# One fp32 pick matmul in place of three bf16 ones in a convolution, Mamba and mixture-of-experts kernel

## The chip, the cores and the metric

The kernel runs on one core of a Trainium2 chip. The metric is the device time of one execution in microseconds (us); the median of several executions counts. TensorE (PE) does matmuls, VectorE (DVE), ScalarE (ACT) and GpSimd (POOL) work elementwise, SyncE (SP) issues DMAs. Each engine runs its own list in order, and semaphores tie the lists together.

## The reference

Eight images of 56 by 56 pixels and 64 channels pass three stages: 32 parallel bottleneck paths (1x1, 3x3, 1x1 convolution, batch norm, ReLU), a Mamba block that is scanned forwards and backwards over all 3136 tokens of the image, and a mixture of 8 experts with top-2 routing. What matters here is the scan:

```python
dt = jax.nn.softplus(dbc[..., :DT_RANK] @ dt_proj_w.T + dt_proj_b)
A = -jnp.exp(A_log)
dA = jnp.exp(dt[..., None] * A)
dBu = dt[..., None] * Bm[:, :, None, :] * xs[..., None]
_, hs = jax.lax.associative_scan(combine, (dA, dBu), axis=1)
y = jnp.einsum('blds,bls->bld', hs, Cm) + xs * Dvec
```

`xs` is called u in the kernel. There are 128 inner channels and 16 states, so 2048 recurrences per direction.

## The kernel before

An image is cut into 7 chunks of 448 tokens. A step k is one chunk in one direction, so an image has 14 steps; a step has 16 slots, one for each scan group of 8 channels times 16 states on 128 partitions. 224 slots make an image, 8 images 1792. In one pass over an image's slots the kernel scans that image, does the experts of the image before (`de`) and the convolutions of the one after (`nxt`), so that all three stages share the engines. `conv_at`, `tokens_at` and `expert_at` say in which slot a chunk of the other two stages has its turn: the convolutions stand in about the first hundred slots, the experts from slot 104 on. The order on each engine is written out slot by slot.

A slot n of the scan goes like this. PE's `pick_du(n)` (L644) spreads dt*u of the group's 8 channels over 128 partitions: a matmul with a 0/1 matrix `pick[:, i, :]` into one of three PSUM banks. DVE multiplies the bank by B (`bb`, L983) and scans it (L989, `tensor_tensor_scan`) with the decays that ACT made (`dtb`, L824). POOL multiplies the states by C (L1209, `hc`), and PE's `gather_y` (L656) sums four groups at a time. `pick_du(n)` waits until scan n-3 is done (`h_ok`), and in the first slot of a step until POOL has dt*u ready (`dx_ok`).

0/1 weights and three bf16 parts give fp32 exactness: POOL's `part` makes dt*u (L1239) in slot 4 of the step before, and in slots 5 and 6 what is left of it after its top 16 bits, twice (L1243). `top` reads the upper 16 bits of each fp32 as bf16, so the picks read every second 16-bit word of `dux`, and `duz` is the third part.

Between two picks PE does the other stages' jobs in program order: `ring_job` (L708 the experts' first layer, L691 the third convolution, L702 z, L719, L713), `misc_job` (L729, L731, L735, L736, L740, L744, L748), `fold_z` (L768) and `down` (L781). Jobs marked "act" are taken by ACT (L868 the GELU, L879 u), "dve" by DVE (L1014, L1126). The fp32 matmuls of these jobs show in the profile as two matmul records each.

Of the kernel before, what the change touches and what calls it, by code (L numbers as in the profile page):

```python
# [20 lines left out]
CH = ROWS * WW  # L21
# [63 lines left out]
def build(nc, T):  # L85
    ctx = ExitStack()
    with ctx:
        def sb(name, shape, dt=F32):
            return ctx.enter_context(nc.sbuf_tensor(name, shape, dt))
# [11 lines left out]
        quad_mask = sb("quad_mask", [96, 8])  # L101
        four_mask = sb("four_mask", [96, 4])
        rank8 = sb("rank8", [TT, EX])
        pick = sb("pick", [128, DS, 128], BF16)
        gather = sb("gather", [128, 56])
        half_pow = sb("half_pow", [128, 82])
        w1 = sb("w1", [C, 128])
# [33 lines left out]
        u = sb("u", [DI, 2, CH])  # L141
        zy = sb("zy", [DI, 2, CH])
        sp = sb("sp", [128, 3, CH])
        dux = sb("dux", [128, 2, 2, CH])
        duz = sb("duz", [128, 2, CH], BF16)
        dtb = [sb(f"dtb{j}", [128, 4, CH]) for j in range(4)]
        bb = sb("bb", [128, 2, CH])
        cb = sb("cb", [128, 2, CH])
# [270 lines left out]
        def rev(ap, d):  # L419
            return ap[:, ::-1] if d else ap  # L420

        def top(ap):
            return ap.bitcast(BF16)[:, 1::2]

        def emit(p, run, de, nxt, x_img=None, o_img=None):

            def first_half(k):
# [63 lines left out]
            with nc.Block() as block:  # L491
# [141 lines left out]
                def _(pe):  # L633
                    MM, TR = nc.tensor.matmul, nc.tensor.transpose

                    def pick_du(n):
                        k, i = n // DS, n % DS
                        if i == 0 and k:
                            pe.wait_ge(dx_ok, 3 * k)
                        if n >= 3:  # L640
                            pe.wait_ge(h_ok, n - 2)
                        for a in range(3):
                            part = duz[:, k % 2, :] if a == 2 else top(dux[:, k % 2, a, :])
                            last = MM(ps[BU[n % 3]][:, 0:CH], pick[:, i, :], part, start=(a == 0), stop=(a == 2))  # L644
                        last.then_inc(bu_ps, 1)

                    def gather_y(b):
                        k, j = b // 4, b % 4
# [166 lines left out]
                def _(act):  # L815
# [66 lines left out]
                    def soft_in(kk):  # L882
                        act.wait_ge(m_ps, misc_made("dt", kk))
                        if n2(kk - 1) >= 0:
                            act.wait_ge(dt_out, 16 * (n2(kk - 1) + 1))
                            act.wait_ge(dx_ok, 3 * n2(kk - 1) + 1)
                        A.activation(sp[:, 1, :], ps[MB][:, 0:CH], ACT.Relu, bias=dvec[kk % 2][:, 1:2])
                        A.activation(sp[:, 0, :], ps[MB][:, 0:CH], ACT.Abs, bias=dvec[kk % 2][:, 1:2]).then_inc(m_act, 1)
                        act.wait_ge(m_act, by_act("dt", kk))
                        A.activation(sp[:, 0, :], sp[:, 0, :], ACT.Exp, scale=-1.0).then_inc(dt_e, 1)  # L890
                        act.wait_ge(dt_e, n1(kk) + 1)
                        A.activation(sp[:, 2, :], sp[:, 0, :], ACT.Ln, bias=1.0).then_inc(dt_l, 1)
# [305 lines left out]
                @block.gpsimd  # L1198
                def _(pool):
                    P_ = nc.gpsimd  # L1200

                    def by_c(n):
                        k, i = n // DS, n % DS
                        pool.wait_ge(h_ok, n + 1)
                        if i == 0 and k:
                            pool.wait_ge(m_act, by_act("cc", k))
                        if n >= 8 and n % 4 == 0:
                            pool.wait_ge(y_acc, (n - 8) // 4 + 1)
                        P_.tensor_tensor(hc[:, n % 8, :], hs[:, n % RH, :], cb[:, k % 2, :], ALU.mult).then_inc(hc_ok, 1)  # L1209

                    def keep_states(n):
                        k, i = n // DS, n % DS
                        at = 0 if k % 2 else CH - 1
                        P_.tensor_copy(state[:, k % 2, i - 1:i + 1], hs[:, n % RH - 1:n % RH + 1, at]).then_inc(st_ok, 1)

                    def soft_le(kk):
                        if n1(kk) >= 0:
                            pool.wait_ge(dt_l, n1(kk) + 1)
                        P_.tensor_tensor(sp[:, 2, :], sp[:, 2, :], sp[:, 0, :], ALU.add).then_inc(sp_ch, 1)

                    def soft_ym(kk):
                        pool.wait_ge(sp_ch, 3 * n2(kk) + 1)
                        P_.tensor_scalar(sp[:, 0, :], sp[:, 0, :], 1.0, -1.0, ALU.add, ALU.add).then_inc(sp_ch, 1)

                    def soft_log(kk):
                        pool.wait_ge(sp_ch, 3 * n2(kk) + 2)
                        P_.tensor_tensor(sp[:, 2, :], sp[:, 2, :], sp[:, 0, :], ALU.subtract).then_inc(sp_ch, 1)

                    def soft_dt(kk):
                        pool.wait_ge(sp_ch, 3 * n2(kk) + 3)  # L1230
                        P_.tensor_tensor(sp[:, 1, :], sp[:, 2, :], sp[:, 1, :], ALU.add).then_inc(dt_ok, 1)

                    def part(kk, a):
                        x = dux[:, kk % 2]
                        if a == 0:
                            pool.wait_ge(dt_ok, n2(kk) + 1)
                            if run and kk >= 2:
                                pool.wait_ge(bu_ps, DS * (kk - 1))
                            P_.tensor_tensor(x[:, 0, :], sp[:, 1, :], u[:, kk % 2, :], ALU.mult).then_inc(dx_ok, 1)  # L1239
                        else:  # L1240
                            pool.wait_ge(dx_ok, 3 * n2(kk) + a)
                            out = x[:, 1, :] if a == 1 else duz[:, kk % 2, :]
                            P_.tensor_tensor(out, x[:, a - 1, :], top(x[:, a - 1, :]), ALU.subtract).then_inc(dx_ok, 1)  # L1243

                    def remainder(c, a):
                        if a == 1:
                            pool.wait_ge(r_act, taken("second", c))
                        else:
                            pool.wait_ge(h2_mid, 2 * c + 1)
                        P_.tensor_tensor(h2[:, c % 2, :], h2[:, c % 2, :], h2p[:, c % 2, a - 1, :], ALU.subtract)\  # L1250
                            .then_inc(h2_r, 1)

                    def power(q, asked, done, c):
                        pool.wait_ge(asked, c + 1)
                        P_.tensor_tensor(q[:, 1].rearrange("p a k -> p (a k)"), q[:, 0].rearrange("p a k -> p (a k)"),  # L1255
                                         half_pow[0:TT, 0:2 * KT], ALU.pow).then_inc(done, 1)

                    def add_pair(P):
                        c, i = P // PAIRS, P % PAIRS
                        pool.wait_ge(ye_dve, P + 1)  # L1260
                        if i > 1:
                            pool.wait_ge(ye_sum, (PAIRS - 1) * c + i - 1)
                        P_.tensor_tensor(yw[:, c % 2, :], yw[:, c % 2, :], yw[:, 2 + i % 2, :], ALU.add).then_inc(ye_sum, 1)  # L1263

                    for n in range(SLOTS):
                        k, i = n // DS, n % DS
                        if run and n < G:
                            by_c(n)
                            if i % 2 == 1:
                                keep_states(n)  # L1270
                        if k < STEPS and second_half(k):
                            if i == 0:
                                soft_le(k + 1)
                            if i == 1:
                                soft_ym(k + 1)
                            if i == 2:
                                soft_log(k + 1)
                            if i == 3:
                                soft_dt(k + 1)
                            if i in (4, 5, 6):  # L1280
                                part(k + 1, i - 4)
                        if nxt:
                            for c in chunk_at(n, lambda c: conv_at(c) - 10):
                                remainder(c, 1)
                            for c in chunk_at(n, lambda c: conv_at(c) - 8):
                                remainder(c, 2)
                            for c in chunk_at(n, lambda c: conv_at(c) + 16):
                                power(pw, pw_req, pw_done, c)
                        if de:
                            for c in chunk_at(n, lambda c: tokens_at(c) + 2):  # L1290
                                power(pwd, pd_req, pd_done, c)
                            for i in range(1, PAIRS):
                                for c in chunk_at(n, lambda c: expert_at(c) + SUM_AT[i]):
                                    add_pair(c * PAIRS + i)
# [88 lines left out]
```

## Time and profile before

| | |
|---|---|
| median of 3 runs | 6195.65 us (6192.53 to 6197.56) |
| profiled execution | 6191.58 us, its span 6189.8 us |
| mean granted TensorE clock | 0.879 of full speed |
| DVE, PE, POOL, ACT busy | 80%, 75%, 58%, 54% of the span |

Busy time is the union of an engine's instructions. PE's matmuls are pipelined, so that one record reaches into the next; how long a matmul occupies PE is read from start to start in the timeline. The granted clock is 1 at 2.4 GHz and 0.5 at 1.2 GHz, the only two levels that stand in this trace; 0.879 is a mean over both.

### The profile page before, as it was taken

Reading aid. Unit: us, or ns where it says so; the run is one execution under the profiler, and the core shown is the slowest. Engines: PE = TensorE matmul, PEld = TensorE weight load, DVE = VectorE, ACT = ScalarE, POOL = GpSimd, SP = SyncE. Lnnn points to the kernel's source line nnn. Section 1 sums busy time; section 2 is a strip of 40 time slices with the busy share of each in tenths; the row PEclk is TensorE's granted clock in tenths of the full one; section 3 lists DMA queues with packets and bytes.
Section 4 is the critical chain, followed back from the end, with each engine's and each line's share of the span. In section 5 each row is a group of like instructions: output and inputs, shape, how many; then the busy total and the mean of one; then the engine's idle time right before and its main releaser. Section 6 shows DMA issues by size and latency. Waiting matters only on the chain. (4 is left out here: it accounts for less than half of the span.)

```text
span 6189.8 us, 73173 instructions
## 1 busy us (share of the span) xinstructions
PE 4617.9 (75%) x22102; PEld 1965.8 (32%) x22102; DVE 4981.5 (80%) x7813; ACT 3360.1 (54%) x5452; POOL 3568.2 (58%) x3873
## 2 busy tenths in 40 slices
PE   3677767787777786777877778677777778777778
PEld 1333223333233332333323333233333333322323
DVE  2368977899688996889868998689976899899974
ACT  1354445466554665546655466455665456555657
POOL 1156875555655666656665566555665556686641
PEclk9688988889888998989988899888998889988989
DMA  3365556433463335633356333653336533453320
GB/s 77 88 150 136 126 134 154 108 77 79 117 155 93 81 82 125 151 85 79 85 135 146 80 77 90 144 135 76 80 92 146 130 77 76 108 128 82 77 46 6
DMA packets 261972, 636.55 MB, mean 103 GB/s; under 512 B 104500, under 2 KB 176180, under 8 KB 261428
## 3 DMA queue, kind: packets, MB, share of 16 engines
q1 hardware_dynamic: 261556, 631.64, 43.5%
q8 instruction: 183, 3.00, 0.2%
q14 instruction: 233, 1.91, 0.1%
HBM read 547.47 MB, written 84.07 MB: 102 GB/s over the span
## 5 line engine op out<-in xcount | busy, mean ns | idle before, releaser
L1209 POOL TENSOR_TENSOR hc<-hs,cb 128x448 f32<-128x448 f32 x1792 | 2061.1, 1151 | 2142.8 <-DVE hs L989 1947.6
L989 DVE TENSOR_TENSOR_SCAN hs<-dtb,state,ps 128x448 f32<-128x448 f32 x1792 | 2055.1, 1147 | 243.0 <-DVE ps L983 4.9
L644 PE MATMUL ps<-dux,pick 128*128 128x448 bf16 x3584 | 1106.6, 392 | 468.6 <-DVE hs L989 401.3
L983 DVE TENSOR_TENSOR ps<-ps,bb 128x448 f32<-128x448 f32 x1792 | 1113.3, 621 | 235.1 <-PE ps L644 218.6
L824 ACT ACTIVATE dtb<-dtb,decay 128x448 f32<-128x448 f32 x1792 | 1097.4, 657 | 278.7 <-DMA dtb<-dt_scratch 275.3
L868 ACT ACTIVATE h<-ps,be 128x448 f32<-128x448 f32 x896 | 537.7, 634 | 468.4 <-PE ps L708 467.1
L644 PE MATMUL ps<-duz,pick 128*128 128x448 bf16 x1792 | 683.1, 381 | 0.0
L644 PEld LDWEIGHTS ps<-dux,pick 128*128 128x128 bf16 x3584 | 290.4, 102 | 1102.9 <-DVE hs L989 654.1
L708 PE MATMUL ps<-work,we1s 128*128 128x448 bf16 x2688 | 610.2, 365 | 24.4 <-ACT h L868 24.4
L691 PE MATMUL ps<-h,w 96*128 96x448 bf16 x896 | 334.5, 402 | 353.5 <-DVE acc L1014 149.2
L781 PE MATMUL ps<-h,we 128*64 128x448 f32 x1792 | 438.7, 614 | 145.8 <-DVE work L1126 141.7
L856 ACT ACTIVATE rz<-ps,bnb 128x448 f32<-128x448 f32 x448 | 282.2, 630 | 389.9 <-PE ps L768 200.9
L656 PE MATMUL ps<-hc,gather 128*32 128x448 f32 x3584 | 483.3, 615 | 12.0 <-POOL hc L1209 11.4
L1014 DVE SCALAR_TENSOR_TENSOR acc<-ps,nb,acc 128x448 f32<-128x448 f32 x392 | 262.6, 670 | 165.9 <-PE ps L691 165.2
L708 PEld LDWEIGHTS ps<-work,we1s 128*128 128x128 bf16 x2688 | 256.5, 101 | 309.1 <-ACT h L868 75.3
L768 PE MATMUL ps<-ident,rz 128*112 128x128 f32 x1792 | 333.2, 318 | 0.0
L768 PEld LDWEIGHTS ps<-ident,rz 128*112 128x112 f32 x1792 | 252.9, 156 | 148.1 <-issue 97.7
L691 PEld LDWEIGHTS ps<-h,w 96*128 96x128 bf16 x896 | 91.6, 104 | 608.3 <-DVE acc L1014 216.3
L1263 POOL TENSOR_TENSOR work<-work 128x448 f32<-128x448 f32 x168 | 191.0, 1137 | 133.1 <-DVE work L1126 133.1
L644 PEld LDWEIGHTS ps<-duz,pick 128*128 128x128 bf16 x1792 | 184.9, 103 | 214.9 <-issue 58.6
L912 ACT ACTIVATE work<-ps 128x448 bf16<-128x448 f32 x56 | 30.5, 545 | 402.5 <-PE ps L744 402.2
L781 PEld LDWEIGHTS ps<-h,we 128*64 128x64 f32 x1792 | 127.3, 148 | 343.3 <-issue 230.7
(187 smaller groups left out, 7109.7 us busy)
## 6 DMA issues: line engine op xcount, KB each, us to landing
dtb<-dt_scratch SPq DMA_DIRECT2D x448, 896.0 KB, 6.5
work<-h_scratch SPq DMA_DIRECT2D x168, 290.0 KB, 4.7
xw<-xn_scratch SPq DMA_DIRECT2D x112, 227.0 KB, 4.7
dt_scratch<-sp SPq DMA_DIRECT2D x112, 224.0 KB, 1.9
h_scratch<-h2p SPq DMA_DIRECT2D x168, 112.0 KB
h<-h_scratch SPq DMA_DIRECT2D x56, 336.0 KB, 4.1
h_scratch<-h1s SPq DMA_DIRECT2D x56, 232.0 KB, 2.3
h<-h_scratch SPq DMA_DIRECT2D x56, 224.0 KB, 4.7
```

The lines of the kernel that those rows point to most:

```text
L644: last = MM(ps[BU[n % 3]][:, 0:CH], pick[:, i, :], part, start=(a == 0), stop=(a == 2))
L656: last = MM(ps[YB][32 * q:32 * q + 32, 0:CH], gather[:, 24 - 8 * j:56 - 8 * j], hc[:, (4 * b + q) % 8, :], start=False, stop=(j == 3), ski ...
L691: last = MM(out[:, 0:CH], w3[:, j // 2, 2 * (j % 2):2 * (j % 2) + 2, :].rearrange("p a b -> p (a b)"), h3v[:, c % 2, j // 2, :], start=Tru ...
L708: last = MM(out[:, 0:CH], we1s[i][:, m, :], tok_parts[:, c % 2, i // 2, :], start=(i == 0), stop=(i == 2))
L768: last = MM(ps[AB][0:TT, j * 128:(j + 1) * 128], src[:, j * TT:(j + 1) * TT], ident[:, :], is_transpose=True, start=(m == 0 and j == 0), s ...
L781: last = MM(ps[AB][C * i:C * i + C, 0:CH], we2[:, ORDER[g % MT], :], hg[:, g % 8, :], start=(g % 4 < 2), stop=(g % 4 >= 2))
L824: A.activation(a, a, ACT.Exp, scale=decay[k % 2][:, i:i + 1]).then_inc(a_ok, 1)
L856: last = A.activation(rz[:, (c * n + m) % 4, :], out[:, 0:CH], ACT.Relu, bias=bnb[:, 2 + j:3 + j])
L868: last = A.activation(hg[:, of % 8, :], out[:, 0:CH], ACT.Gelu, bias=be1[:, m:m + 1])
L983: V.tensor_tensor(bank, bank, bb[:, k % 2, :], ALU.mult).then_inc(bu_ok, 1)
L989: V.tensor_tensor_scan(rev(hs[:, n % RH, :], d), rev(dtb[i // 4][:, i % 4, :], d), rev(bank, d), state[:, d, i:i + 1], ALU.mult, ALU.add). ...
L1209: P_.tensor_tensor(hc[:, n % 8, :], hs[:, n % RH, :], cb[:, k % 2, :], ALU.mult).then_inc(hc_ok, 1)
```

## The change

`pick` becomes fp32, each pick is one fp32 matmul, and POOL makes only dt*u (`weigh_u`); the two subtractions and the third part are gone. The waits on `dx_ok` count one instead of three.

```diff
-        pick = sb("pick", [128, DS, 128], BF16)
+        pick = sb("pick", [128, DS, 128])
...
-        dux = sb("dux", [128, 2, 2, CH])
-        duz = sb("duz", [128, 2, CH], BF16)
+        dux = sb("dux", [128, 2, CH])
...
                     def pick_du(n):
                         k, i = n // DS, n % DS
                         if i == 0 and k:
-                            pe.wait_ge(dx_ok, 3 * k)
+                            pe.wait_ge(dx_ok, k)
                         if n >= 3:
                             pe.wait_ge(h_ok, n - 2)
-                        for a in range(3):
-                            part = duz[:, k % 2, :] if a == 2 else top(dux[:, k % 2, a, :])
-                            last = MM(ps[BU[n % 3]][:, 0:CH], pick[:, i, :], part, start=(a == 0), stop=(a == 2))
-                        last.then_inc(bu_ps, 1)
+                        MM(ps[BU[n % 3]][:, 0:CH], pick[:, i, :], dux[:, k % 2, :], start=True, stop=True)\
+                            .then_inc(bu_ps, 1)
...
-                            act.wait_ge(dx_ok, 3 * n2(kk - 1) + 1)
+                            act.wait_ge(dx_ok, n2(kk - 1) + 1)
...
-                    def part(kk, a):
-                        x = dux[:, kk % 2]
-                        if a == 0:
-                            pool.wait_ge(dt_ok, n2(kk) + 1)
-                            if run and kk >= 2:
-                                pool.wait_ge(bu_ps, DS * (kk - 1))
-                            P_.tensor_tensor(x[:, 0, :], sp[:, 1, :], u[:, kk % 2, :], ALU.mult).then_inc(dx_ok, 1)
-                        else:
-                            pool.wait_ge(dx_ok, 3 * n2(kk) + a)
-                            out = x[:, 1, :] if a == 1 else duz[:, kk % 2, :]
-                            P_.tensor_tensor(out, x[:, a - 1, :], top(x[:, a - 1, :]), ALU.subtract).then_inc(dx_ok, 1)
+                    def weigh_u(kk):
+                        pool.wait_ge(dt_ok, n2(kk) + 1)
+                        if run and kk >= 2:
+                            pool.wait_ge(bu_ps, DS * (kk - 1))
+                        P_.tensor_tensor(dux[:, kk % 2, :], sp[:, 1, :], u[:, kk % 2, :], ALU.mult).then_inc(dx_ok, 1)
...
-                            if i in (4, 5, 6):
-                                part(k + 1, i - 4)
+                            if i == 4:
+                                weigh_u(k + 1)
```

On PE, slots 8 to 10 of a step in the experts' stage stood like this before (one program matmul is one unit of "x"; L644 is the pick, L708 the experts' first layer, L652 and L656 the skip and the gather of y):

```order
L644 MATMUL ps<-dux,pick 128x448 x2
L644 MATMUL ps<-duz,pick 128x448
L708 MATMUL ps<-work,we1s 128x448 x6
L644 MATMUL ps<-dux,pick 128x448 x2
L644 MATMUL ps<-duz,pick 128x448
L708 MATMUL ps<-work,we1s 128x448 x6
L652 MATMUL ps<-u,skip 128x448
L656 MATMUL ps<-hc,gather 32x448 x4
L644 MATMUL ps<-dux,pick 128x448 x2
L644 MATMUL ps<-duz,pick 128x448
```

and of the change, where the lines behind the shorter text are six lower (L638 is the pick, L702, L646 and L650 the three others):

```order
L638 MATMUL ps<-dux,pick 128x448
L702 MATMUL ps<-work,we1s 128x448 x6
L638 MATMUL ps<-dux,pick 128x448
L702 MATMUL ps<-work,we1s 128x448 x6
L646 MATMUL ps<-u,skip 128x448
L650 MATMUL ps<-hc,gather 32x448 x4
L638 MATMUL ps<-dux,pick 128x448
```

Three bf16 matmuls have become one fp32 matmul in the same place, and nothing else on PE has moved.

On POOL, slots 4 to 6 of a step stood like this before (L1209 is the product with C, L1231 the last instruction of the softplus, L1214 a copy of two states):

```order
L1231 TENSOR_TENSOR sp<-sp 128x448
L1209 TENSOR_TENSOR hc<-hs,cb 128x448
L1239 TENSOR_TENSOR dux<-sp,u 128x448
L1209 TENSOR_TENSOR hc<-hs,cb 128x448
L1214 COPY state<-hs 128x2
L1243 TENSOR_TENSOR dux<-dux 128x448
L1209 TENSOR_TENSOR hc<-hs,cb 128x448
L1243 TENSOR_TENSOR duz<-dux 128x448
L1209 TENSOR_TENSOR hc<-hs,cb 128x448
```

and of the change (L1225, L1203, L1231 and L1208 in that order of first sight):

```order
L1225 TENSOR_TENSOR sp<-sp 128x448
L1203 TENSOR_TENSOR hc<-hs,cb 128x448
L1231 TENSOR_TENSOR dux<-sp,u 128x448
L1203 TENSOR_TENSOR hc<-hs,cb 128x448
L1208 COPY state<-hs 128x2
L1203 TENSOR_TENSOR hc<-hs,cb 128x448 x2
```

The two subtractions are gone, and the products with C close up.

## Rows read from the trace of the kernel before

**Rows 1.** The page: span, and each engine's busy time

```profile
span 6189.8 us, 73173 instructions
PE 4617.9 (75%) x22102; PEld 1965.8 (32%) x22102; DVE 4981.5 (80%) x7813; ACT 3360.1 (54%) x5452; POOL 3568.2 (58%) x3873
```

**Rows 2.** Groups of instructions on DVE: busy, mean ns | idle before, releaser

```profile
L989 DVE TENSOR_TENSOR_SCAN hs<-dtb,state,ps 128x448 f32<-128x448 f32 x1792 | 2055.1, 1147 | 243.0 <-DVE ps L983 4.9 <-POOL hc L1209 2.0 <-ACT dtb L824 1.0
L983 DVE TENSOR_TENSOR ps<-ps,bb 128x448 f32<-128x448 f32 x1792 | 1113.3, 621 | 235.1 <-PE ps L644 218.6
...
L1094 DVE TENSOR_TENSOR lg<-rank,l 112x32 f32<-112x32 f32 x112 | 85.3, 761 | 3.9
L1089 DVE TENSOR_TENSOR lg<-lg,l 112x32 f32<-112x32 f32 x112 | 79.9, 713 | 3.9
```

**Rows 3.** Line L644: before it PE idled until; who waited for it

```profile
  DVE hs L989: 1055.4, 811
...
  DVE ps L983: 218.6, 135
```

**Rows 4.** Timeline of PE in the experts' stage: start us, us, what

```profile
2853.01 3.26 PE L781 MATMUL ps<-h,we 128*64 128x448 f32 x8 [1.62 <-DVE work L1126]
2856.20 0.82 PE L644 MATMUL ps<-dux,pick 128*128 128x448 bf16 x2
...
2858.17 0.56 PE L644 MATMUL ps<-dux,pick 128*128 128x448 bf16 x2
...
2859.89 0.91 PE L652 MATMUL ps<-u,skip 128*128 128x448 f32 x2
...
2867.01 1.02 PE L702 MATMUL ps<-xw,wz 64*128 64x448 f32 x2 [0.16 <-ACT h L868]
...
2868.85 0.57 PE L644 MATMUL ps<-dux,pick 128*128 128x448 bf16 x2
...
2869.45 0.91 PE L735 MATMUL ps<-xw,wx 128*128 128x448 f32 x2
2870.20 0.92 PE L736 MATMUL ps<-xw,wx 128*128 128x448 f32 x2
```

**Rows 5.** Timeline of ACT behind that stretch

```profile
2871.15 0.63 ACT L879 ACTIVATE u<-ps,dvec 128x448 f32<-128x448 f32 x1 [1.76 <-PE ps L736]
```

**Rows 6.** Timeline of PE in the convolutions' stage

```profile
1776.96 0.36 PE L691 MATMUL ps<-h,w 96*128 96x448 bf16 x1 [1.81 <-ACT h2p L848]
...
1782.63 0.56 PE L644 MATMUL ps<-dux,pick 128*128 128x448 bf16 x2
...
1783.22 0.91 PE L740 MATMUL ps<-u,wdt 128*128 128x448 f32 x2
```

**Rows 7.** Timeline of PE at the lower clock

```profile
2702.22 0.95 PE L644 MATMUL ps<-dux,pick 128*128 128x448 bf16 x2
...
2703.34 1.70 PE L740 MATMUL ps<-u,wdt 128*128 128x448 f32 x2
2704.83 0.58 PE L691 MATMUL ps<-h,w 96*128 96x448 bf16 x1
```

**Rows 8.** Groups of weight loads by shape: busy, mean ns

```profile
L644 PEld LDWEIGHTS ps<-dux,pick 128*128 128x128 bf16 x3584 | 290.4, 102 | 1102.9 <-DVE hs L989 654.1 <-issue 368.7
L740 PEld LDWEIGHTS ps<-u,wdt 128*128 128x128 f32 x224 | 47.0, 213 | 42.4 <-issue 28.9 <-ACT u L879 4.3
```

**Rows 9.** Groups of POOL by shape

```profile
L1243 POOL TENSOR_TENSOR duz<-dux 128x448 bf16<-128x448 f32 x112 | 106.1, 948 | 0.1
L1243 POOL TENSOR_TENSOR dux<-dux 128x448 f32<-128x448 f32 x112 | 105.7, 943 | 0.1
```

**Rows 10.** Timeline of DVE, where POOL works at 2865.27 to 2866.40

```profile
2865.49 0.96 DVE L1089 TENSOR_TENSOR lg<-lg,l 112x32 f32<-112x32 f32 x1
2866.48 0.19 DVE L1090 TENSOR_TENSOR lg<-lg,rank 112x32 f32<-112x32 f32 x1
```

**Rows 11.** Stretches: length, busy PE, PEld, DVE, ACT, POOL, granted clock

```profile
1900.00:2000.00 100.00, 64.84 (x283) 31.77 (x283) 90.55 (x159) 36.56 (x61) 53.01 (x55) 0.78 0.36 84
2100.00:2200.00 100.00, 83.81 (x402) 33.35 (x401) 90.74 (x151) 67.88 (x111) 60.38 (x65) 0.92 0.33 77
```

More of the change, by code:

```diff
@@ L420, in rev @@
             return ap[:, ::-1] if d else ap
-        def top(ap):
-            return ap.bitcast(BF16)[:, 1::2]
         def emit(p, run, de, nxt, x_img=None, o_img=None):
```

## The prediction

> **What bounds the kernel now.** I looked at the page's busy line first. DVE is busy 80% of the span and PE 75%, and no engine is full [rows 1]. So the end is set by a chain that changes engines, and a mean share does not tell what a longer matmul costs.
>
> The groups of DVE come next. Multiply and scan take 0.62 + 1.15 us in each of 1792 slots, 3168 us in all, about half of the span; DVE waits directly for a pick for only 218.6 us [rows 2]. The view of the pick's line says the same from the other side: 135 times DVE stood waiting for a pick, and 811 times PE stood idle before a pick until a scan had freed its bank [rows 3]. In those 811 slots PE has time to spare. In the other 981 the pick stood in a queue behind other PE work, and whether its length counts depends on what waits at the end of that queue.
>
> Then the timeline, to see who waits at the end. In the experts' stage PE starts at 2853.01, released by DVE, and runs without a gap over 0.2 us until its matmul of 2870.20 is done [rows 4]. ACT stood waiting 1.76 us for exactly that matmul, to make u and then, in order behind it, the decays that the scans need [rows 5]. Five picks lie in this run (2856.20, 2858.17, 2861.63, 2864.96, 2868.85; the two not in the rows are like the others). A step takes 6189.8 / 112 = 55 us; the chain's other 37 us there belong to DVE and ACT. In the convolutions' stage a run of the same kind begins at 1776.96 released by ACT and ends in the matmul of dt at 1783.22 [rows 6]; three picks lie in it, and one more in the run before it. So of 16 picks 5 and 4 are on the chain that sets the pace: 4.5/16 x 1792 = 504 picks. This is the number on which all hangs, and it is read from two steps of 112.
>
> **The change part by part.**
>
> A pick at full clock. Three bf16 matmuls take 1782.63 to 1783.22, 0.59 us from start to start [rows 6]. An fp32 matmul of the same size (128 rows, 128 columns, 448 wide) takes 2869.45 to 2870.20, 0.75 us [rows 4]. That is +0.16. An fp32 matmul has two records and two loads of weights. Where it comes directly behind a matmul on the whole array the second load is hidden and the pair lasts 0.91 (L652); behind a switch of the array's shape it lasts 1.02 (L702) [rows 4], +0.11 more. Of the nine picks on the chain four come behind the gather, the transposes or the down projection in such a switch, so 4/9 x 0.11 = 0.05 on the mean. At full clock a pick on the chain costs +0.21.
>
> A pick at half clock: 2702.22 to 2703.34 is 1.12 for three bf16, 2703.34 to 2704.83 is 1.49 for the fp32 matmul [rows 7], +0.37.
>
> The mean granted clock of 0.879 means that 2 x 0.121 = 24% of the time is at half. Mean price 0.76 x 0.21 + 0.24 x 0.37 = 0.25 us. On the chain: 504 x 0.25 = **+126 us**. The other 1288 picks grow too, but 811 of them have PE's idle time as cover; if that cover is gone, they cost as much each.
>
> The load of fp32 weights takes 213 ns here, against 102 for bf16 [rows 8]; that is where the 0.11 behind a switch comes from. The Trainium skill (TensorE: Matmul & The Clock Gate, LDWEIGHTS) gives a load as columns over 1.2 GHz whatever the type, an estimate of 107 ns for 128 columns. By it the second load would hide nearly everywhere, the 0.05 would drop out, and the sum would be 107 instead of 126. The row decides for 213.
>
> POOL. Two subtractions of 0.95 us in each of 112 steps go, 212 us of 3568 [rows 9, 1]. POOL itself holds nobody: the scan's wait for it is 2.0 us [rows 2]. But POOL's instructions hold small DVE ones: L1089 took 0.96 us while POOL worked and L1090, of the same shape, 0.19 right after [rows 10]. The subtractions are 6% of POOL's work. The two groups of this kind in the rows have means of 0.76 and 0.71 us over 224 instructions [rows 2], so 224 x 0.55 = 123 us of DVE's time were held; for the other small ones I take as much again, 250 in all. 6% of it is 15, and about half of that lies on the chain: **-8 us**. Bounds: 0, if the products that close up hold DVE instead, and -30, if each of the 112 steps gives back about 0.27 us. The picks' data are ready two slots earlier, in slot 4 instead of 6, nine slots before anybody needs them; that is worth nothing.
>
> The clock. PE will be busier, and a busier PE has been granted more: 64.84 us busy in a stretch of 100 went with 0.78, 83.81 with 0.92 [rows 11], 0.0074 per us. The change adds about 1792 x 0.2 = 360 us, 5.8 in 100, which by that slope would give +0.04. I do not take it whole, since part of the slope is the reverse, work that arrives bunched, and the longer run thins PE's work again; a third of it, 0.013, turns 11% of the time at half clock into full. PE holds about a third of the chain (18 of 55 us in the step read), some 2000 us, 24% of them at half clock, 490 us; 11% of these at double speed save 27. **-27 us**; bounds 0 and, by the whole slope, -80.
>
> The waits change in their numbers only, no DMA changes, and the matrix is built once before the first image: nothing.
>
> **The sum.** 126 - 8 - 27 = +91 on the profiled execution's 6191.6, so 6283. Its median stands 4 us above it: 6287, and I say **6285 us**, 1.4% slower. Bounds on the chain's part: only the 135 picks that DVE stood waiting for give 135 x 0.25 = 34; all 981 without idle time before them give 245.
>
> **The rivals.**
>
> *More of PE's queue counts (0.20).* In the bursts a slot of PE (pick and six matmuls) takes 1.97 us, 2856.20 to 2858.17 [rows 4], against 1.77 on DVE [rows 2]. If picks behind which today a DVE path of nearly the same length runs all come to count, it is 245 - 8 - 27 = +210: 6405, in general 6330 to 6410. For it: PE and DVE are both near full in that stretch. Against: the 1.97 holds a stretch at half clock, and 811 picks surely have cover.
>
> *Hidden (0.11).* Only the directly awaited picks count: 34 - 8 - 27 = 0, about 6195. For it: DVE is busiest, and waits for picks just 135 times. Against: the 1.76 us that ACT waited behind the run [rows 5] is a wait for picks that no row books under their line.
>
> *Faster, by the clock (0.07).* If the added work keeps PE from falling to half clock altogether more often than the slope says, the chain's PE part shrinks: with the granted clock at 0.95 the half share falls from 24% to 10%, and 14/24 of 490 us at double speed save 143, so 126 - 8 - 143 = -25: 6170. It decides once the clock passes 0.94. Against: the slope, taken whole, gives 0.92. The Trainium skill (TensorE: Matmul & The Clock Gate, Why this matters for your kernels) says to avoid idle gaps between matmuls, since the clock falls behind them; by that rule a pick that fills more of a gap helps, and the trace agrees in sign [rows 11], but the gaps here are waits for scans that 0.16 us does not fill.
>
> That the change does not do what it says would mean an fp32 matmul of another form than the kernel's others. The order of the changed kernel has one such matmul per pick, as the other fp32 ones stand in it; I give it nothing of its own.
>
> **How the numbers follow.** My forecast has 0.62, its own range 6240 to 6330. With 0.20 above, 0.11 at no change and 0.07 below, the range of 8 in 10 leaves out the two low cases and the top of the high one: 6210 to 6370. A measurement of this kernel tells about 0.2% (12 us) from no change. Slower: 0.62 + 0.20 + 0.03 of the hidden case = 0.85. Same: 0.06. Faster: 0.07 + 0.02 of the hidden case = 0.09.
>
> **What would show it.** In the changed kernel's profile: 3584 fp32 records under L638, a pick 0.75 us from start to start at full clock and 0.86 behind the gather; POOL busy some 210 us less; DVE's busy time nearly unchanged and its idle time up by about 90; the granted clock near 0.89. The PE run from the down projection to the matmul of u should be about 1.2 us longer, and ACT's wait at its end should be longer by as much. I am wrong if the pick takes another time than 0.75, if the clock moves past 0.92, or if DVE's idle time grows by less than 40 or more than 150.

## The result

| | before | changed |
|---|---|---|
| median | 6194.09 us (4 runs) | 6273.61 us (4 runs, 6259.40 to 6279.64) |
| profiled execution, span | 6191.58, 6189.8 us | 6271.75, 6270.0 us |
| mean granted clock | 0.879 | 0.891 |

The ratio is 1.0125, 95% interval 1.0107 to 1.0143: slower by 78 us (66 to 89); the two medians lie 80 apart. Forecast was 6285 and slower by 91. Further down, too, an effect in us is the ratio applied to the kernel before on the same chip, and can differ from the difference of the medians by some us.

The page of the changed kernel:

```profile
span 6270.0 us, 69365 instructions
...
PE 4953.6 (79%) x20310; PEld 2097.9 (33%) x20310; DVE 4962.5 (79%) x7813; ACT 3359.8 (54%) x5452; POOL 3368.6 (54%) x3649
```

Against [rows 1] PE is busy 336 us more, POOL 200 us less, and DVE 19 us less. DVE's idle time was 6189.8 - 4981.5 = 1208 us and is 6270.0 - 4962.5 = 1308: the whole loss is time in which DVE stands still, 99 us more of it.

The groups (busy, mean ns | idle before, releaser) and the view of the pick's line say whom it waits for:

```profile
L638 PE MATMUL ps<-dux,pick 128*128 128x448 f32 x3584 | 1882.2, 616 | 377.6 <-DVE hs L983 308.6
L977 DVE TENSOR_TENSOR ps<-ps,bb 128x448 f32<-128x448 f32 x1792 | 1113.1, 621 | 338.8 <-PE ps L638 328.3
```

```profile
  DVE hs L983: 885.1, 727
...
  DVE ps L977: 328.3, 249
```

DVE stood waiting for a pick 249 times and 328 us, against 135 times and 218.6 us in [rows 2, 3]; PE stood idle for a scan before 727 picks, against 811. So on balance 84 picks lost their cover.

The run of PE that [rows 4] showed, in the same step of the changed kernel (start us, us, what):

```profile
2890.80 3.26 PE L775 MATMUL ps<-h,we 128*64 128x448 f32 x8 [1.61 <-DVE work L1120]
2893.99 1.02 PE L638 MATMUL ps<-dux,pick 128*128 128x448 f32 x2
2894.84 1.30 PE L702 MATMUL ps<-work,we1s 128*128 128x448 bf16 x6
2895.98 0.92 PE L638 MATMUL ps<-dux,pick 128*128 128x448 f32 x2
2896.73 1.30 PE L702 MATMUL ps<-work,we1s 128*128 128x448 bf16 x6
...
2899.60 1.02 PE L638 MATMUL ps<-dux,pick 128*128 128x448 f32 x2
...
2903.19 1.02 PE L638 MATMUL ps<-dux,pick 128*128 128x448 f32 x2
...
2907.34 1.02 PE L638 MATMUL ps<-dux,pick 128*128 128x448 f32 x2
2908.19 0.91 PE L729 MATMUL ps<-xw,wx 128*128 128x448 f32 x2
2908.94 0.92 PE L730 MATMUL ps<-xw,wx 128*128 128x448 f32 x2
```

and ACT behind it:

```profile
2907.33 0.54 ACT L857 ACTIVATE zy<-ps 128x448 f32<-128x448 f32 x1
2909.90 0.63 ACT L873 ACTIVATE u<-ps,dvec 128x448 f32<-128x448 f32 x1 [2.03 <-PE ps L730]
```

Behind a matmul on the whole array the pick takes 2895.98 to 2896.73, 0.75 us; behind the gather or the down projection it takes 0.85 (2893.99 to 2894.84, 2907.34 to 2908.19) and lasts 1.02 in place of 0.92. The prediction, from other fp32 matmuls in [rows 4], had 0.75 and 0.86. From the run's start to its last matmul it is 18.14 us, against 17.19 in [rows 4]: +0.95, five picks' worth. ACT waits 2.03 us behind it, against 1.76 in [rows 5]: 0.27 more, and not the whole growth of the run, as the prediction said. In the kernel before ACT's instruction ahead of that wait was this one:

```profile
2868.84 0.54 ACT L863 ACTIVATE zy<-ps 128x448 f32<-128x448 f32 x1
```

It hangs on the same PE run, so that it ends 16.37 us behind the run's start before and 17.07 in the changed kernel, 0.70 later. u begins 18.14 us behind it before and 19.10 in the changed kernel. So ACT is held 0.96 us longer, all of the run's growth, but most of it shows in front of the wait.

### The profile page after: what moved, and what is told of

Its sections match the earlier page's. It is cut to its first block and busy times, and to the rows that moved or that the text cites. A ratio compares the mean times of both kernels' runs of the same rounds, so it can differ in the third digit from the quotient of the medians.

```text
span 6270.0 us, 69365 instructions
## 1 busy us (share of the span) xinstructions
PE 4953.6 (79%) x20310; PEld 2097.9 (33%) x20310; DVE 4962.5 (79%) x7813; ACT 3359.8 (54%) x5452; POOL 3368.6 (54%) x3649
## 5 line engine op out<-in xcount | busy, mean ns | idle before, releaser
L1203 POOL TENSOR_TENSOR hc<-hs,cb 128x448 f32<-128x448 f32 x1792 | 2057.8, 1149 | 2423.7 <-DVE hs L983 2166.9
L638 PE MATMUL ps<-dux,pick 128*128 128x448 f32 x3584 | 1882.2, 616 | 377.6 <-DVE hs L983 308.6
L638 PEld LDWEIGHTS ps<-dux,pick 128*128 128x128 f32 x3584 | 621.6, 205 | 1021.4 <-DVE hs L983 576.5
L702 PE MATMUL ps<-work,we1s 128*128 128x448 bf16 x2688 | 602.3, 362 | 7.8 <-ACT h L862 7.8
L650 PE MATMUL ps<-hc,gather 128*32 128x448 f32 x3584 | 462.2, 591 | 9.8 <-POOL hc L1203 9.8
L702 PEld LDWEIGHTS ps<-work,we1s 128*128 128x128 bf16 x2688 | 254.1, 100 | 372.4 <-issue 129.0
L873 ACT ACTIVATE u<-ps,dvec 128x448 f32<-128x448 f32 x112 | 70.9, 633 | 259.2 <-PE ps L730 259.2
```

Source lines behind the costliest of these rows:

```text
L638: MM(ps[BU[n % 3]][:, 0:CH], pick[:, i, :], dux[:, k % 2, :], start=True, stop=True)\
L650: last = MM(ps[YB][32 * q:32 * q + 32, 0:CH], gather[:, 24 - 8 * j:56 - 8 * j], hc[:, (4 * b + q) % 8, :], start=False, stop=(j == 3), ski ...
L702: last = MM(out[:, 0:CH], we1s[i][:, m, :], tok_parts[:, c % 2, i // 2, :], start=(i == 0), stop=(i == 2))
```

## The experiments

Theory of the path: a pick counts where it stands in an unbroken PE run for whose end ACT or DVE waits; some 504 of 1792 do, at 0.25 us each; the clock gives part of it back. Rivals: every queued pick counts alike; only the 135 directly awaited ones do; the fp32 form is what is slow; POOL's part decides. All runs below are compared with the kernel before on the same chip. The mean granted clock of the kernel before was 0.876 there, over 20 runs beside the first four experiments, and 0.8765 over 18 beside the next four.

**Which picks count.** Three kernels have the fp32 pick in some slots of each step only; together they cover all 16. To make room for both matrices, small tables of the setup share the memory of the states. In f32_cover ACT also waits for all three of POOL's instructions where it waited for the first; its trace shows no wait of ACT for them.

```diff
+        WIDE = (8, 9, 10, 11, 12)
...
+                        if i in WIDE:
+                            MM(ps[BU[n % 3]][:, 0:CH], pick32[:, WIDE.index(i), :], dux[:, k % 2, 0, :],
+                               start=True, stop=True).then_inc(bu_ps, 1)
+                            return
```

f32_runs, slots 8 to 12:

> The kernel before with the fp32 pick in slots 8 to 12 of each step only (5 of 16 picks); POOL still splits dt*u. Slots 8 to 12 are the five picks of the unbroken PE run in the experts' stage. Theory of the path (a pick counts where it stands in a PE run that somebody waits for): about 49 of an image's picks on the chain are in these slots, 392 in all, x 0.25 = 98, less 8 for the clock: +90 us against before, more than the whole change. Rival, every queued pick counts alike: 5/16 of 126 - 27 = +31. Rival, only directly awaited picks count: under +15.

f32_burst, `WIDE = (0, 1, 2, 3)`:

> The kernel before with the fp32 pick in slots 0 to 3 only (4 of 16); POOL still splits. In the experts' stage these slots have a burst of the experts' first layer too, but the chain was read as DVE's there. Theory of the path: about 10 picks of an image on the chain, 80 x 0.25 = 20, less 7 for the clock: +13 us. Rival, all alike: 4/16 of 99 = +25. Rival, PE and DVE are level in the bursts (a PE slot of pick and six matmuls 1.73 us, DVE 1.77), so that a longer pick makes PE the bound there: up to 7 steps x 4 x 8 x 0.16 = +36.

f32_cover, `WIDE = (4, 5, 6, 7, 13, 14, 15)`:

> The kernel before with the fp32 pick in the other seven slots, 4 to 7 and 13 to 15. POOL still makes both subtractions, but the third part goes to a scratch tile and the bf16 picks of the other slots read the second part twice, so the last bits of dt*u are lost there; the durations are the same. Theory of the path: some 32 picks on the chain, +8, less 12 for the clock: 0 us, between -12 and +12. Rival, all alike: 7/16 of 99 = +43. If the clock's gain is real, this is the kernel in which it should show nearly alone, with a granted clock above 0.879.

| | picks | ratio (interval) | us | mean clock of its runs |
|---|---|---|---|---|
| f32_runs | 560 | 1.0129 (1.0111 to 1.0147) | +80 | 0.875 |
| f32_burst | 448 | 1.0037 (1.0023 to 1.0051) | +23 | 0.876 |
| f32_cover | 784 | 1.0031 (1.0020 to 1.0042) | +19 | 0.881 |

5 of 16 picks cost as much as the whole change. Per pick that is 0.14 us in slots 8 to 12, 0.05 in the bursts of slots 0 to 3, and 0.024 in the seven others, where a pick is longer by at least 0.16 too. "All alike" (+31, +25, +43) is out: it misses the first by 49 us and the last by 24. "Only directly awaited" (under +15 for the first) is out. The theory of the path said +90, +13 and 0: the order is right, the first a tenth too high, and the other two carry 10 and 19 us more than thought. The last one's interval is +12 to +26 us, at and above the upper end of the -12 to +12 that the theory allowed, although its clock rose by 0.005 as expected. In the bursts the rival of level engines (+36) and the theory (+13) are each about as far off as the other; the measured +23 lies between.

**POOL's subtractions.** Without them and with bf16 picks:

```diff
-        pick = sb("pick", [128, DS, 128])
+        pick = sb("pick", [128, DS, 128], BF16)
...
+                        for a in range(3):
+                            last = MM(ps[BU[n % 3]][:, 0:CH], pick[:, i, :], top(dux[:, k % 2, :]), start=(a == 0), stop=(a == 2))
+                        last.then_inc(bu_ps, 1)
```

(shown against the changed kernel)

> The kernel before without POOL's two subtractions: three bf16 matmuls that all read the upper halves of dt*u, so that the picked values are wrong by a factor and the time of POOL's part stands alone. Theory: -8 us, DVE's busy time down by about 15. Rival, POOL's part is worth the upper bound: -30. Rival, the products that close up hold DVE instead: 0.

Measured: 1.0020 (1.0010 to 1.0031), +12 us, mean clock 0.873. And the changed kernel with the subtractions put back:

```diff
+                    def subtract(kk, a):
+                        pool.wait_ge(dx_ok, 3 * n2(kk) + a)
+                        x = dux[:, kk % 2, :] if a == 1 else dus[:, :]
+                        P_.tensor_tensor(dus[:, :], x, top(x), ALU.subtract).then_inc(dx_ok, 1)
```

> The changed kernel with POOL's two subtractions put back, into a scratch tile that nobody reads. The three kernels with the fp32 pick in some slots, all with the subtractions, gave +78, +20 and +17 us: +115 together, 36 more than the whole change. Theory A, the subtractions are what is between them: this kernel stands near 6195 + 115 = 6310. Theory B, POOL's part is worth about nothing (the kernel without the subtractions alone was 12 slower), and the parts do not add up because the clock rises only when all picks are long: this kernel stands at 6262 to 6285, with a granted clock near 0.89.

Measured: 1.0150 (1.0135 to 1.0165), +93 us, mean clock 0.889. Theory A's 6310 is out; theory B, 6262 to 6285, holds at its upper end (6285.33). Putting POOL's work back and taking it away are two measurements of one thing: its going changed the time by +12 us (6 to 19) beside bf16 picks and by 78 - 93 = -15 beside fp32 ones, with about 15 us of doubt. What it gives back on DVE is the same both times. DVE's busy time, 4981.5 in [rows 1], is 4975.1 without the subtractions, 6 less:

```profile
PE 4675.6 (75%) x22102; PEld 1985.5 (32%) x22102; DVE 4975.1 (80%) x7813; ACT 3359.1 (54%) x5452; POOL 3373.6 (54%) x3649
```

and beside fp32 picks it is 4969.1 with them and 4962.5 without, 7 less:

```profile
PE 4957.9 (79%) x20310; PEld 2096.4 (33%) x20310; DVE 4969.1 (79%) x7813; ACT 3361.1 (53%) x5452; POOL 3565.1 (57%) x3873
```

The prediction took 15. The other 12 of the 19 us that DVE's busy time fell in the changed kernel came with the fp32 picks.

The third matmul of no_split reads every second 16-bit word where the third part lay side by side before; at 0.198 against 0.188 us from start to start that is 504 x 0.01 = 5 us of the 12. The rest is open.

**Length or fp32 form.** The kernel before with four bf16 matmuls in a pick, and with two:

```diff
-                        for a in range(3):
-                            part = duz[:, k % 2, :] if a == 2 else top(dux[:, k % 2, a, :])
-                            last = MM(ps[BU[n % 3]][:, 0:CH], pick[:, i, :], part, start=(a == 0), stop=(a == 2))
+                        for a in range(4):
+                            part = duz[:, k % 2, :] if a >= 2 else top(dux[:, k % 2, a, :])
+                            last = MM(ps[BU[n % 3]][:, 0:CH], pick[:, i, :], part, start=(a == 0), stop=(a == 3))
```

> The kernel before with a fourth bf16 matmul in each pick that adds the third part once more (it changes the last bits of dt*u). It takes PE's array as long as the fp32 matmul, 4 x 0.19, but loads bf16 weights. Theory: +0.19 at full and +0.37 at half clock, mean 0.23, x 504 = 117, less 27 for the clock: +90 us. If the second load of fp32 weights behind a switch of the array's shape costs what was taken (0.05 on the mean), and the strided reads of the bf16 parts are the other difference, this kernel is near the changed one (+79). Rival: what is slow in the change is the fp32 form, not the length: under +40.

Measured: 1.0116 (1.0100 to 1.0132), +72 us, mean clock 0.893. So length alone makes nearly four fifths of what the fp32 pick with subtractions costs (+93), and what is left for the fp32 form is the 21 us between them (the two intervals nearly touch: 1.0132 and 1.0135). The extra load behind a switch, 504 x 0.05 = 25 us, was of that size. "The form is slow" is out.

> The kernel before with two bf16 matmuls in each pick, the third part left out of the picks (POOL still makes it). Theory of the path, the same picks at the same price with the other sign: 504 x 0.23 = -117, plus 27 for a lower clock: -90 us. Rival, next to PE's chain runs another one on DVE of nearly the same length, so that a shorter pick brings less than a longer one costs: -30 to -60.

Measured: 0.9978 (0.9963 to 0.9994), -13 us, mean clock 0.824. Neither theory had this. The rows of the page with the granted clock in 40 slices tell why, for two and for four bf16 matmuls in turn:

```profile
PEclk9688878788887888878888888888888878888879
```

```profile
PEclk9789989899898898989989899888998889998989
```

With two matmuls hardly a slice reaches 9 after the start. The clock fell by 0.052 for 0.19 us less per pick, and rose by only 0.016 for 0.19 us more.

The step of [rows 4] shows what that does. Its stretch of 54 us, with three matmuls in a pick and then with two, has (length, busy PE, PEld, DVE, ACT, POOL, clock):

```profile
2853.00:2907.00 54.00, 43.00 (x206) 17.31 (x207) 49.40 (x81) 34.36 (x57) 32.72 (x36) 0.91 0.33 79
```

```profile
2853.00:2907.00 54.00, 43.17 (x190) 17.13 (x190) 49.42 (x81) 34.46 (x56) 32.78 (x35) 0.82 0.34 79
```

PE does 16 matmuls fewer and is busy as long. In that step's run the first burst of six matmuls behind the first pick took 1.13 us with three (2857.04 to 2858.17) and takes 1.76 with two, as this stretch of bf16_two shows:

```profile
2855.72 3.25 PE L781 MATMUL ps<-h,we 128*64 128x448 f32 x8 [1.61 <-DVE work L1126]
2858.90 0.93 PE L644 MATMUL ps<-dux,pick 128*128 128x448 bf16 x2
2859.63 1.92 PE L708 MATMUL ps<-work,we1s 128*128 128x448 bf16 x6
2861.39 0.56 PE L644 MATMUL ps<-dux,pick 128*128 128x448 bf16 x2
...
2872.66 0.92 PE L736 MATMUL ps<-xw,wx 128*128 128x448 f32 x2
```

From its start to its last matmul the run is 16.94 us, against 17.19. The five picks are 0.9 us shorter together, and the burst at the lower clock takes 0.63 of it back. That is one step. Over all unbroken runs of this kind in the traces (35 to 42 per kernel) the median length is 17.5 us before, 17.0 with two matmuls, 16.8 with two in slots 8 to 12 alone (below) and 18.2 in the changed kernel.

How much time 0.01 of clock is can be estimated within the runs of a single kernel: over the 20 runs of the kernel before a straight line gives 1660 us for 1.0 of clock (its slowest run is 6210.09 us at 0.871, its fastest 6180.37 at 0.881), over 12 runs of no_split 2480, over 12 of bf16_two 2280; but over the 9 of f32_cover only 560. I take 2200. Such a line doesn't say which of the two, clock or time, moves the other. By it the clock took back 0.052 x 2200 = 114 us of bf16_two, and its length was worth about -127, near the -117 of 504 x 0.23. In bf16_four it gave 0.016 x 2200 = 35, and the length cost 72 + 35 = 107. The line is drawn through a narrow stretch of clocks and carried far outside it, so the 114 is an estimate, and the next two kernels speak against its size.

**Both terms apart.** Two matmuls only in the slots that count, and then PE's lost work put back where it should be covered:

```diff
+                        many = 2 if 8 <= i <= 12 else 3
...
+                        many = 2 if 8 <= i <= 12 else 3 if i <= 3 else 4
```

> Two bf16 matmuls in the picks of slots 8 to 12, three elsewhere; the third part of dt*u is left out in those five slots. With two everywhere the time fell by 13 us and the mean granted clock from 0.876 to 0.824. Theory, both terms are real and of opposite sign: length 392 x 0.233 = -91, clock 5/16 of -0.052 = -0.016 at some 2200 us for 1.0 of clock (the slope within the runs of one kernel, 1700 to 2500) = +36: -55 us, with a clock of 0.860. Rival, the parallel DVE chain keeps a shorter pick from bringing anything whatever the clock does: -10 to +5, a little less than with two everywhere.

> As two_runs, with a fourth bf16 matmul (the third part once more, last bits changed) in slots 4 to 7 and 13 to 15, where PE mostly idles before the pick. Theory: the same -91 by length, the clock back at about 0.876, and some +10 for the covered slots that are on the chain after all: -70 us or better, faster than two_runs though PE does more. Rival, longer picks in covered slots only cost: +17 as with the fp32 pick there, so 10 to 20 slower than two_runs.

| | ratio (interval) | us | mean clock (before: 0.874 beside them) |
|---|---|---|---|
| two_runs | 0.9949 (0.9932 to 0.9966) | -32 | 0.864 |
| two_runs_four_cover | 0.9947 (0.9931 to 0.9962) | -33 | 0.870 |

two_runs beats the kernel before and the changed one, and brings more than twice what bf16_two does with a third of the change. That the rest of the shortening in bf16_two was worse than useless fits the clock, which fell by 0.052 there and by 0.010 here. two_runs leaves out the third part of dt*u in 5 of 16 groups, so it is a coarser kernel and not a free gain. But -32 is little more than half of the -55 that was expected, while the same slots lengthened gave 80 of 90. The expectation's rival, -10 to +5, is out. In these slots a shorter pick brings less than a longer one costs, with the clock counted too: by the slope 0.010 of clock cost 22 us, so the length was worth -54, where -91 was expected. This also speaks against the -127 for bf16_two: the other eleven slots would have to make -73 of it, and the theory had -26 for them. So either 0.052 of clock cost less than 114 us, or the two terms don't simply add; which, no run tells. Another reason may be a DVE path of nearly the same length as PE's. For it stands how much DVE has to do in the step shown above: it is busy 49.4 of 54 us in the kernel before. A step cannot become shorter than that by anything on PE, while nothing limits how much longer PE can make it. But the 4.6 us that DVE stands still there are more than the 0.95 that five picks give up, so this is argued and not shown.

The second kernel was meant to be faster than the first and is the same. The fourth matmul in 784 covered picks cost nothing (where the fp32 pick in the same slots had cost 19) and raised the clock by 0.005; whether the two cancel or both are nothing, these runs don't tell.

**A version that failed.** Three rounded parts side by side, five instructions on POOL:

```diff
+        dub = sb("dub", [128, 2, 3, CH], BF16)
...
+                        if a == 1:
                             if run and kk >= 2:
                                 pool.wait_ge(bu_ps, DS * (kk - 1))
+                            P_.tensor_copy(d[:, 0, :], x).then_inc(dx_ok, 1)
+                        elif a == 2:
+                            P_.tensor_tensor(r, x, d[:, 0, :], ALU.subtract).then_inc(dx_ok, 1)
+                        elif a == 3:
+                            P_.tensor_copy(d[:, 1, :], r).then_inc(dx_ok, 1)
+                        else:
+                            P_.tensor_tensor(d[:, 2, :], r, d[:, 1, :], ALU.subtract).then_inc(dx_ok, 1)
```

> A version that may beat both: three bf16 parts, rounded instead of cut and stored side by side, so that no pick reads every second 16-bit word. POOL does five instructions a step in place of three (two more copies). A matmul of a strided part takes 10 ns longer from start to start (0.198 against 0.188), two in a pick: 504 x 0.02 = -10 us. POOL's two more instructions should cost nothing, as taking two away brought nothing. Rival: they hold DVE's small instructions, +8 or more.

Measured: 1.0036 (1.0022 to 1.0050), +22 us, mean clock 0.869. Its page:

```profile
PE 4623.2 (74%) x22102; PEld 1994.9 (32%) x22102; DVE 5010.4 (81%) x7813; ACT 3359.1 (54%) x5452; POOL 3700.9 (60%) x4097
```

DVE is busy 29 us more than in [rows 1] with the same instructions. One group has 35 us of it, more than all, while others have a little less: the small L1090 of the kernel before, which is L1089 here.

```profile
L1090 DVE TENSOR_TENSOR lg<-lg,rank 112x32 f32<-112x32 f32 x112 | 21.5, 192 | 3.8
```

```profile
L1089 DVE TENSOR_TENSOR lg<-lg,rank 112x32 f32<-112x32 f32 x112 | 56.1, 501 | 3.9
```

It is not the copies themselves that stand beside it, but a product with C that comes at another time:

```profile
2874.59 1.18 DVE L1089 TENSOR_TENSOR lg<-lg,rank 112x32 f32<-112x32 f32 x1
2874.59 1.13 POOL L1208 TENSOR_TENSOR hc<-hs,cb 128x448 f32<-128x448 f32 x1
```

So POOL does hold DVE's small instructions, as the rival said, and it had the sign and the size (+8 or more). The clock is also 0.007 lower, some 15 us by the slope above; how the 22 divide is not shown.

## Why the prediction was right

- *The number of picks on the chain, 504.* Read from two steps of 112, and it was the number on which all hung. The three kernels by slots give 80 + 23 + 19 = 122 us with the clock nearly unmoved (0.005 up in the last, which by the slope would hide another 10), where the sum had 126. f32_split, the change without POOL's part, cost 93 us while the clock rose by 0.013, worth 29 by the slope above; that makes 122 too. The parts then add up to more than the whole because the 0.013 of clock came only with all picks long. This second way hangs on the slope, which is an estimate.
- *Where they are.* Slots 8 to 12 carry two thirds (80 of 122), as the run of the experts' stage showed. The theory had 98 there and 28 in the other eleven slots, which cost 42. One is 18 too high and the other 14 too low, so that the total came out better than its parts, and this closeness is luck. Some of the other slots' picks may be new on the chain, as 84 picks lost their cover; that is argued.
- *The price of one.* 0.75 us behind a whole-array matmul and 0.85 in a switch stand in the changed trace, where 0.75 and 0.86 had been taken from other fp32 matmuls. The run of five picks grew by 0.95, not by 1.2, because its first pick stood partly in half clock before (0.84 us from start to start, at 2856.20) and takes 0.85 now. That ACT's wait would grow by as much as the run was wrong: it grew by 0.27, since ACT's instruction before it came later too.
- *The clock, -27.* It rose from 0.879 to 0.891, 0.012 where 0.013 was taken, worth 26 us by the slope within runs. The clock is right in size; the third of the slope that gave 0.013 was a choice with no row behind it, so this is luck as well. What it is worth in time rests on the estimated slope. The reason given, PE's busy share, is right in sign only. It is far from a straight line: 0.052 down for a shorter pick, 0.013 to 0.016 up for a longer one.
- *POOL, -8.* The sign is not shown. Alone the subtractions' removal cost 12 us, beside fp32 picks it gave 15. The term's first step, 15 us less of DVE's busy time, was too large: the subtractions are worth 6 to 7 of it beside either kind of pick. The term was small enough not to matter.
- *The rivals.* "Hidden" and "all queued picks count" fell with the three kernels by slots. "Faster by the clock" would have needed 0.94; the clock went to 0.891.

What stays open: why bf16_two's clock falls as far as it does and how much of its time that cost, why a shorter pick brings less in slots 8 to 12, and where the other 7 of no_split's 12 us come from.

## What to carry to other kernels

When no engine is full, price a longer instruction by the places where its engine runs without a gap towards somebody who waits: two steps of the timeline, followed from release to release, gave 504 of 1792 picks and came near in total, while counting direct waits gave a quarter of it and counting queued ones twice as much. Don't take a shortening for the mirror of a lengthening: in the same five slots it was -32 against +80 us. And where TensorE's clock is not full, compare it before and after each edit: taking matmuls out of all picks (-13 us, clock 0.824) brought less than taking them out of slots 8 to 12 alone (-32 us, clock 0.864).

## What was not expected of the hardware

Leaving out 1792 matmuls of 0.19 us moved the mean granted clock from 0.876 to 0.824, and 13 us of gain were left of the expected 90, while adding as many moved it to 0.893. In one step PE was busy 43.17 of 54 us with 16 matmuls fewer, against 43.00 with them, at a clock of 0.82 against 0.91. And over 20 runs of the unchanged kernel the clock varies from 0.871 to 0.882 and the time by 30 us, the slower runs mostly at the lower clock.
